# Scores of the first 128 queries: the low part of q against the high part of k alone

**Profile.** The page is one execution under the profiler, slowest core; times in us unless marked ns, Lnnn a source line. Parts: engine busy times, 40 slices in busy tenths (PEclk is TensorE's granted clock), DMA queues, the critical chain, the costliest instruction groups (busy, mean ns, idle before and its releaser), DMA issues.

```text
span 581.1 us, 12867 instructions
## 1 busy us (share of the span) xinstructions
PE 564.4 (97%) x4131; PEld 532.3 (92%) x4131; DVE 469.1 (81%) x1476; ACT 370.8 (64%) x1035; POOL 220.9 (38%) x325
## 2 busy tenths in 40 slices
PE   8899999999999999999999999999999898899995
PEld 8799999999999999999999999999998797788884
DVE  5789789778878987797789778977877997878875
ACT  5896656656755756576567657557877776654452
POOL 3773224233223422332233233323446798503320
PEclk9999999999999999999999999999999998999998
DMA  8806000000000000000000000000000000001001
GB/s 324 293 1 227 2 1 3 1 1 0 0 0 0 0 0 0 0 0 0 0 0 0 0 0 0 0 0 1 1 1 2 1 2 0 2 0 37 25 30 57
DMA packets 9152, 14.71 MB, mean 25 GB/s; under 512 B 1568, under 2 KB 6688, under 8 KB 9120
## 3 DMA queue, kind: packets, MB, share of 16 engines
q1 hardware_dynamic: 9120, 14.30, 6.9%
HBM read 12.20 MB, written 2.10 MB: 25 GB/s over the span
## 4 chain that ended last, share of the span: by engine, by line
PE 83%; DVE 7%; POOL 4%; ACT 3%; issue 2%; POOLq 0%; DVEq 0%; ACTq 0%
PE bank L649 67%; PE bank L735 5%; PE bank L751 5%; PE bank L754 2%; PE bank L659 2%; DVE raw L1764 1%; PE bank L864 1%; ACT prob L1141 1%; PE bank L1048 1%; POOL qkv L468 1%; POOL prob L508 1%; DVE prob L1532 1%; ACT raw L1330 0%; DVE raw L1761 0%; POOL qkv L485 0%
## 5 line engine op out<-in xcount | busy, mean ns | idle before, releaser
L521 POOL TENSOR_SCALAR prob<-prob,rowinv 128x256 f32<-128x256 f32 (+1 forms) x127 | 96.3, 771 | 273.3 <-DVE rowinv L1548 273.3
L649 PE MATMUL bank<-xT,big 128*128 128x256 f32 x984 | 129.7, 284 | 0.1
L649 PEld LDWEIGHTS bank<-xT,big 128*128 128x128 f32 x984 | 123.4, 192 | 1.0 <-issue 0.2
L1141 ACT ACTIVATE prob<-prob,negmax 128x128 f32<-128x128 f32 (+1 forms) x256 | 112.8, 444 | 9.5 <-DVE negmax L1532 9.5
L649 PE MATMUL bank<-wp,oT 128*128 128x256 f32 x768 | 102.5, 283 | 0.2
L649 PEld LDWEIGHTS bank<-wp,oT 128*128 128x128 f32 x768 | 96.8, 190 | 1.2 <-DVE oT L1486 0.7
L1103 ACT ACTIVATE qT<-bank 128x512 fp32r<-128x512 f32 x68 | 40.6, 597 | 72.8 <-PE bank L649 72.7
L649 PE MATMUL bank<-pT,v 128*128 128x512 f32 (+1 forms) x384 | 80.0, 343 | 0.1
L649 PEld LDWEIGHTS bank<-pT,v 128*128 128x128 f32 x384 | 63.1, 189 | 9.5 <-issue 0.5
L1486 DVE TENSOR_TENSOR pT<-bank,pT 128x512 fp32r<-128x512 f32 (+1 forms) x128 | 65.1, 550 | 3.1 <-ACT pT L1103 3.0
L1103 ACT ACTIVATE pT<-bank 128x512 fp32r<-128x512 f32 (+1 forms) x128 | 55.2, 483 | 12.1 <-PE bank L751 10.0
(11 more groups left out here) (180 smaller groups left out, 965.1 us busy)
## 6 DMA issues: line engine op xcount, KB each, us to landing
raw<-in_wq SPq DMA_DIRECT2D x4, 512.0 KB, 7.0
raw<-in_wp SPq DMA_DIRECT2D x4, 512.0 KB, 7.3
x<-in_x SPq DMA_DIRECT2D x7, 256.0 KB, 7.0
out<-x SPq DMA_DIRECT2D x7, 256.0 KB, 2.1
raw<-in_w_gu SPq DMA_DIRECT2D x2, 640.0 KB, 5.1
raw<-in_w_in SPq DMA_DIRECT2D x1, 768.0 KB, 4.6
raw<-in_w_down SPq DMA_DIRECT2D x1, 640.0 KB, 6.8
raw<-in_wk SPq DMA_DIRECT2D x1, 512.0 KB, 3.8
```

The source lines that it names most:

```text
L521: m = pool.tensor_scalar(prob[:, j % 2, 0, a:b], prob[:, j % 2, 0, a:b], rowinv[:, j % 2, r:r + 1], None, ALU.mult)
L649: m = pe.matmul(out, lhs(a), rhs(b), start=first and i == 0, stop=last and i == len(passes) - 1, skip_group_check=True)
L1141: m = act.activation(prob[:, j % 2, i, a:b], prob[:, j % 2, i, a:b], ACT.Exp, scale=-1.0, bias=negmax[:, 2 * i + r:2 * i + r + 1], accum_o ...
```

**Old kernel.**

| | before |
|---|---|
| median of 3 runs | 582.9 us |
| the profiled execution, its own time | 582.94 us |
| its span in the profile | 581.1 us |
| TensorE products, busy | 564.4 us, 97% of the span |
| TensorE weight loads, busy | 532.3 us, 92% |
| VectorE, busy | 469.1 us, 81% |
| ScalarE, busy | 370.8 us, 64% |
| GpSimd, busy | 220.9 us, 38% |
| mean granted clock of TensorE | 0.994 |
| score line of queries 0 to 127 (L735), products | 256, 46.1 us busy, mean 302 ns |

**Task.**

```python
qkv = jnp.einsum('bsh,ph->bsp', x, weight_qkv).reshape(b, s, NKV, GROUP)
q = qkv[..., :QPG * D].reshape(b, s, NKV, QPG, D)
k = qkv[..., QPG * D:(QPG + 1) * D]
v = qkv[..., (QPG + 1) * D:]
scores = jnp.einsum('bsgqd,btgd->bgqst', q, k) * scale
causal = jnp.tril(jnp.ones((s, s), dtype=bool))
scores = jnp.where(causal, scores, jnp.finfo(scores.dtype).min)
attn = jax.nn.softmax(scores, axis=-1)
out = jnp.einsum('bgqst,btgd->bsgqd', attn, v)
```

**Change tried.** For queries 0 to 127 the high part of q meets both parts of k, as before, in one product of 256 moving columns. The low part of q meets the high part of k alone, in a product of 128 moving columns that is added into the first half of the head's columns. The product of the two low parts is no longer formed. The number of products and of weight loads is the same.

```diff
                 for i in range(2):
-                    for a in range(2):
-                        m = pe.matmul(bS0[:, i * S:(i + 1) * S], qT[:, a, i, 0:P], kT[:, :, g, 0:P], start=a == 0,
-                                      stop=a == 1, skip_group_check=True)
+                    pe.matmul(bS0[:, i * S:(i + 1) * S], qT[:, 0, i, 0:P], kT[:, :, g, 0:P], start=True, stop=False,
+                              skip_group_check=True)
+                    m = pe.matmul(bS0[:, i * S:i * S + P], qT[:, 1, i, 0:P], kT[:, 0, g, 0:P], start=False, stop=True,
+                                  skip_group_check=True)
                 m.then_inc(s_sp, 1)
```

**Effect.** Change in run time: -0.24%.

The median is 581.53 us (580.9 to 582.63 over 8 runs) against 583.06 us before in the same rounds: a ratio of 0.9976, 95% interval 0.9966 to 0.9987. The kernel is faster by 1.5 us, a quarter of one per cent.

What follows compares the result with a forecast made beforehand. The prediction took TensorE to bound the kernel where the change acts. 128 narrow products at 216 ns in place of 120, 96 ns more each, add 12.3 us and give 595.2 us, range 579.0 to 597.0.

Steps and rivals of the forecast that it cites:

- cases that pull the other way: Score-line products cheaper than 120 ns: 65 ns ending at 575.9 us, or 109 ns at 581.5; faster by over 0.2%: 0.36.
- what was called likeliest: Score line's narrow products lose the single-pass pace: 96 ns more each, 12.3 us slower; slower by over 0.2%: 0.50.
- TensorE sets the end where the change acts, so each product counts in full: Between 200 and 300 us TensorE is busy throughout, so each product's cost or saving reaches the end, times 128.
- A product costs 0.43 ns per column and some 10 ns, so 128 columns would stream in 65 ns: Score line: price read from products of 256 and 512 columns; 55 ns less for each of 128, 7.0 us.
- The narrow product falls to the pace of unsplit products and costs 216 ns: Score line: half of an unsplit product's 433 ns, 96 ns above the 120 replaced; 12.3 us over 128 products.
- The case set between that loss and a gain of 7 us: Score line: narrow products at the transposes' 109 ns, 11 ns less each, 1.4 us over 128, ending at 581.5 us.
- a gain of 7 us: Strongest opposite case, score line: price line through 256 and 512 columns holds, 7.0 us saved, ending at 575.9 us.

**Why the prediction was wrong: the narrow product is short, but the next weights are not there.**

The forecast was 595.2 us, slower by 12.3 us; the kernel took 581.53 us against 583.06, faster by 1.5 us. The time lies within the range of 579.0 to 597.0 only because the range also took in cases that pull the other way; what was called likeliest has the wrong sign. Below, a narrow product is one of the 128 products of q's low part, which the change gave 128 moving columns; a wide one has 256; and the stretch is the time from the first to the last start of the score line of queries 0 to 127, 63 steps of the loop.

**TensorE sets the end where the change acts, so each product counts in full: right in most steps.** It is busy for 100 of 100 us in the loop before and after. With the products of q's low part left out altogether the stretch became 13.2 us shorter, and 53 of its 63 steps 233 to 252 ns shorter, 120 ns for each of two products: the pace that was read for a product of 256 columns. In nine steps nothing was gained: the first three, and six in which loads of weights then waited 0.3 us each for VectorE. The change gained nothing in those nine either (-3 to 12 ns), against 21 ns in each of the 53; that is about 0.2 us of its missing gain.

**A product costs 0.43 ns per column and some 10 ns, so 128 columns would stream in 65 ns: right for the streaming, not for the pace.** In the trace after, the product behind a narrow one starts 60 ns after it, but finishes 170 ns after the narrow one has finished. The pair of wide and narrow takes 230 ns and not 185. The row behind the price per column was described wrongly, though its sum used the right counts: the eighteen products in 2.49 us are three of 512 columns and fifteen of 256, not six and twelve (in the whole attention each kind of attend product counts 192, three a step).

**The narrow product falls to the pace of unsplit products and costs 216 ns: this is the step that failed.** It was taken from products in plain float32, which take 433 ns for 256 columns, and no row showed that pace for split parts. The pair of 230 ns leaves some 110 ns for the narrow one, 10 less than before. And those 110 ns are no price of its columns: with 64 moving columns in place of 128 the kernel took 581.81 us, its stretch of 415.9 us unchanged.

**The case set between that loss and a gain of 7 us, 109 ns for a narrow product because loads of weights can't follow faster, 581.5 us: this is what happened,** but it was set behind the wrong one. The main cause of the measured outcome is the load of the next product's weights. A load of 128 columns of these split parts takes about 108 ns in the stream (64 columns fewer shorten its record from 192 to 138 ns), and in the trace no load begins before the product ahead of it has started. 256 moving columns, about 110 ns of streaming, just cover it; 128 columns leave the next product waiting. So of the 55 ns that each narrow product no longer streams about 45 come back as a wait of the product behind it, and 10 ns times 128 is 1.3 us.

Two kernels with the same work show which load it is. Both run the two wide products first and then the two narrow ones, and in each one narrow product has 64 columns of weights. Where that is the second one, whose load follows the start of a narrow product, the kernel took 579.40 us (0.9931 of before, 0.9919 to 0.9943) and the narrow products follow each other at 60 ns. Where it is the first, whose load runs while a wide product streams, it took 580.87 us (0.9966, 0.9953 to 0.9978) and the distance is 110 ns. Shortening the load of both narrow products in the change's own order, each behind a wide product, gave 581.64 us, no gain over the change; so it is not that a product with fewer columns of weights is itself shorter. Nor is it the adding into columns that the product just before has written: the second kernel's order avoids that, and its stretch is 416.0 us against the change's 415.9.

That the transposes, whose 109 ns gave this case its number, are held up by their loads as well is not shown. The records of their loads, of 128 columns too, take 140 ns, where the score line's take 190 ns for 128 columns and 138 for 64:

```profile
L751 PEld LDWEIGHTS bank<-ident,prob x256: 138/140/143, 19.1 to 439.8; 128*128 128x128 f32 x128
```

No run changes the transposes, so that their pace and the narrow products' agree may be luck.

The Trainium skill states on "TensorE: Matmul & The Clock Gate", section "Back-to-back issue gap", that in a stream of loads and products the spacing is set by both. These runs agree: 230 ns a pair, and 60 or 110 ns between the same two narrow products depending on the load. The Trainium skill's section "LDWEIGHTS (loading the stationary operand)" on that page has the load at the number of weight columns over 1.2, in ns, which is 107 ns for 128 columns and 53 ns for 64. The 54 ns by which 64 columns fewer shorten the load's record here agree. The Trainium skill's section "Back-to-back issue gap" also puts a product of 128 columns at about 81 ns sustained; here it is about 110 ns, and the measurement decides. By the load's 107 ns the case to back ahead of the run would have been the one of 581.5 us; by the 81 ns it would have been a gain of some 5 us (39 ns times 128). Both are estimates from that page.

**What to carry to other kernels.**

Before a product is made narrower, ask what its streaming covers: the load of the next product's weights. In this kernel the load of 128 columns of weights (about 108 ns) is worth 256 moving columns (about 110 ns of streaming). Narrowing below that gave back 10 of 55 ns a product; taking the products away gave back the whole 120 ns in the steps that TensorE sets, and narrowing with a short load behind it brought the narrow product down to 60 ns. In a trace, look at the starts of the loads: where they already follow each other at about the time of one load (some 118 ns apart in the score line before), narrower products have little to gain. A pace taken from narrow rows of another kind, such as the transposes here, is a guess until a run tests it.

**What the runs showed of the hardware that was not expected.**

- A load whose record was 54 ns shorter changed nothing in the time where a wide product ran ahead of it (581.64 us with a narrow low product against 581.53 with the whole load, and a stretch of 417.0 against 417.2 us with a wide one), and a load of the same size gave 41 ns a step where a narrow product ran ahead of it. The place of a load counts, not its length alone.
- The wait for weights hides in the record of the product that waits: the median record of the wide products of the score line went from 282 to 336 ns, and TensorE counts as busy all the while (100 of 100 us). The waits of TensorE that the profile lists do not show it.
- Products of split parts (float32r) keep the low price per column at 128 and at 64 moving columns too: on the chain of work they take 0.06 us and 0.03 us, where 256 columns take 0.12.
- Loads of 128 columns do not all have records of one length: 190 ns for the split parts of the score line and 140 ns for the transposes.
